# Two layers of attention on Trainium2: bias rows broadcast in two parts, and probabilities times V turned round in four column tiles

## The chip, the cores and the metric

The kernel runs on the 8 cores of one Trainium2 chip, each with 4 of the 32 sequences; the cores don't talk to each other. The metric is the device time of the slowest core in microseconds, the median of several runs.

## The reference

Two layers work on x of 32 x 128 x 512 float32, with 16 heads of 32. Each normalizes its rows, forms q, k and v with 512x512 weights, mixes v over the tokens, normalizes the result y, scales and shifts it by values from a condition vector of 1024 (a 1024x1024 product, "film"), applies silu, multiplies by a 512x512 weight OW and adds x and a bias.

```
layer 0:  q = softmax over the head's 32 channels; k = softmax over the tokens (masked tokens out)
          attn = k^T v per head;  y = q attn
layer 1:  att = softmax(q k^T + mask);  v = (xn @ v_w + v_b) * mask;  y = att v
both:     e = silu(emb) @ emb_w + emb_b;  scale, shift = split(e)
          x = x + silu(layer_norm(y) * (1 + scale) + shift) @ out_w + out_b
```

## The kernel before

A **unit** u is one layer of one pair of sequences: units 0 and 1 are layer 0 of pairs 0 and 1, units 2 and 3 layer 1 of them; s is the sequence in the pair. Each engine has its program written out by hand; semaphores join them. The order is that of the calls at the end of each engine's block, and the diff moves calls there. Products with weights are made from a rounded upper part and a lower part (hi and lo), three products instead of one.

- **The weight stream.** SyncE loads 32 pieces of 512 KB (`load`, L333) into a ring of four slots. A piece is asked for when its slot has been read: by ScalarE (`upper`, L513) and VectorE or GpSimd (`lower`, L431) for the weights KW, QW, VW, OW, by TensorE for the pieces of the film product (`embed`, L1010). `embed` is called four times per layer with two pieces each. Its products have 32 columns of weights and go to four tiles of the array, side by side.
- **The bias rows.** `wide` has 4 rows of 512: the v bias of layer 0, that of layer 1, and the two output biases. ScalarE broadcasts them to 128 partitions in one DMA (L661). VectorE's `v_read_out` uses the first two, GpSimd's `bias_res` (L417) adds the last two to `res`, which holds x.
- **Layer 1's attention.** The 16 heads are taken in chunks of 4 (C = 4 chunks per sequence, 8 per pair). `rough` and `maxima` (VectorE, L1343) find row maxima, `turn_max` and `split_shift` make shifts of them. `scores(p, n)` makes a chunk of 128x512 keys by queries (L1078, L1082), `expose(p, n)` (ScalarE, L621) its exponentials `prob`, and `times_v(p, n)` (L1103) the product with v. There, each head's prob is the weight operand and v the moving one, with a column of ones behind each head's 32, so that the sum of the probabilities comes out as column 33; three heads' columns (99) are moved, and two thirds are overwritten later. In the loop, `times_v` follows `scores` two chunks later.
- **Behind it.** `y_read_out` (VectorE, L1366 to L1378) divides by the sums and takes statistics, `y_root` (GpSimd) the root, `y_norm` normalizes, `turn_y` (TensorE, L956) transposes, `z_form`, `tanh`, `u_form`, `u_upper`, `u_lower` make silu, `out_rows` (L989, L994) multiplies by OW (for unit 2, sequence 0, split in `out_begin` and `out_end`), `out_add` (L1416) adds `res`, and SyncE stores. The last unit does this in two parts per sequence.

A float32 product appears in the records of TensorE as two, a transpose or a product of rounded parts as one.

## Time and profile before

| | us |
|---|---|
| median of 3 runs | 186.27 (185.01 to 186.54) |
| profiled execution, device time | 184.46 |
| its span on the slowest core (core 5) | 182.9 |
| spans of the 8 cores | 179.5 to 182.9 |
| TensorE busy on core 5 | 171.1 |
| VectorE, ScalarE, GpSimd busy | 121.7, 85.4, 61.7 |
| DMA moved on core 5 | 23.37 MB, mean 128 GB/s |

The device time has 1.56 us more than the span of the slowest core. All times of rows count from the start of the core's span, and are those of core 5 where no other is named.

### The profile page before, as it was taken

Reading aid. Unit: us, or ns where it says so; the run is one execution under the profiler, and the core shown is the slowest. Engines: PE = TensorE matmul, PEld = TensorE weight load, DVE = VectorE, ACT = ScalarE, POOL = GpSimd, SP = SyncE. Lnnn points to the kernel's source line nnn. Section 1 sums busy time; section 2 is a strip of 40 time slices with the busy share of each in tenths; the row PEclk is TensorE's granted clock in tenths of the full one; section 3 lists DMA queues with packets and bytes.
Section 4 is the critical chain, followed back from the end, with each engine's and each line's share of the span. In section 5 each row is a group of like instructions: output and inputs, shape, how many; then the busy total and the mean of one; then the engine's idle time right before and its main releaser. Section 6 shows DMA issues by size and latency. Waiting matters only on the chain.

```text
span 182.9 us, 3626 instructions; the slowest of 8 cores (179.5 to 182.9 us)
## 1 busy us (share of the span) xinstructions
PE 171.1 (94%) x1104; PEld 140.2 (77%) x1104; DVE 121.7 (67%) x281; ACT 85.4 (47%) x130; POOL 61.7 (34%) x98
## 2 busy tenths in 40 slices
PE   5889999599997999899999999999999999999893
PEld 5889757377985788789697587789999757879681
DVE  5679899555486996799597497503328896034781
ACT  4789927065667282951452042656134400535250
POOL 7600398900298634050632221037261202001100
PEclk9999999879999999999999999999999999999999
DMA  5896899578533410307786890000004370100013
GB/s 137 254 288 197 250 256 276 200 245 216 231 111 124 161 68 0 113 5 254 205 238 234 167 271 20 0 0 4 0 0 115 70 163 2 57 4 0 0 61 115
DMA packets 12477, 23.37 MB, mean 128 GB/s; under 512 B 1189, under 2 KB 7333, under 8 KB 12330
## 3 DMA queue, kind: packets, MB, share of 16 engines
q1 hardware_dynamic: 12024, 22.04, 40.6%
q10 hardware_dynamic: 434, 1.10, 2.6%
q8 instruction: 9, 0.15, 0.3%
q14 instruction: 10, 0.08, 0.2%
HBM read 18.94 MB, written 1.05 MB: 109 GB/s over the span
## 4 chain that ended last, share of the span: by engine, by line
PE 55%; DVE 11%; issue 9%; ACT 8%; DMA 8%; POOL 5%; ACTq 1%; DVEq 1%; POOLq 0%; SPq 0%
PE bank_a L827 6%; PE bank_b L827 6%; DMA raw<-stream 4%; DMA cols_sb<-cols 4%; PE bank_y L1103 4%; POOL w_lo L431 4%; PE bank_t L1010 4%; PE bank_b L1078 3%; PE bank_a L1078 3%; PE bank_t L1103 3%; PE bank_y L989 2%; PE bank_y L956 2%; ACT q_wide L637 2%; ACT w_hi L513 2%; DVE yz L1392 2%
## 5 line engine op out<-in xcount | busy, mean ns | idle before, releaser
L431 POOL TENSOR_TENSOR w_lo<-raw,w_hi 128x512 fp32r<-128x512 f32 x18 | 23.3, 1324 | 38.4 <-ACT w_hi L513 20.7
L513 ACT CAST w_hi<-raw 128x1024 fp32r<-128x1024 f32 x16 | 16.2, 1044 | 3.5 <-DMA raw<-stream 2.3
L437 POOL TENSOR_TENSOR v<-v,cols_sb 128x512 f32<-128x512 f32 x4 | 4.5, 1118 | 27.6 <-DVE v L1313 27.6
L827 PE MATMUL bank_a<-xT_hi,w_hi 128*128 128x256 f32 x48 | 12.5, 293 | 0.2 <-issue 0.2
L1392 DVE TENSOR_SCALAR yz<-bank_y,film 128x128 f32<-128x128 f32 x28 | 9.5, 405 | 4.4 <-PE bank_y L956 4.4
L827 PE MATMUL bank_a<-xT_hi,w_lo 128*128 128x256 f32 x48 | 12.0, 283 | 0.0
L621 ACT ACTIVATE prob<-bank_a,score_off 128x512 f32<-128x512 f32 x8 | 5.4, 687 | 13.6 <-PE bank_a L1082 13.6
L400 POOL TENSOR_TENSOR y_rstd<-y_moments,eps 128x1 f32<-128x1 f32 x8 | 1.6, 196 | 27.5 <-DVE y_moments L1378 27.5
L417 POOL TENSOR_TENSOR res<-res,wide_rows 128x512 f32<-128x512 f32 x8 | 10.5, 1334 | 0.0
L1010 PE MATMUL bank_t<-raw,cond_pad 128*32 128x512 f32 x64 | 8.5, 615 | 2.0 <-DMA raw<-stream 2.0
L1366 DVE RECIPROCAL y_sum<-bank_y 128x16 f32<-128x16 f32 (+1 forms) x5 | 1.2, 236 | 13.4 <-PE bank_y L1103 13.4
L827 PEld LDWEIGHTS bank_a<-xT_hi,w_hi 128*128 128x128 f32 x48 | 9.2, 191 | 1.2 <-issue 1.2
L756 PE MATMUL bank_a<-ident 128*128 128x128 f32 x56 | 8.1, 313 | 1.9 <-POOL ident L447 1.9
L756 PEld LDWEIGHTS bank_a<-ident 128*128 128x128 f32 x56 | 7.8, 227 | 1.9 <-issue 1.9
L1329 DVE SCALAR_TENSOR_TENSOR kT<-bank_a,cols_sb,kT 128x256 fp32r<-128x256 f32 x8 | 3.5, 481 | 8.6 <-ACT kT L601 8.6
L827 PEld LDWEIGHTS bank_a<-xT_hi,w_lo 128*128 128x128 f32 x48 | 9.2, 191 | 0.0
L595 ACT CAST u_hi<-yz 128x512 fp32r<-128x512 f32 (+1 forms) x10 | 5.3, 535 | 8.2 <-DVE yz L1401 8.2
L534 ACT ACTIVATE yz<-yz,y_shift,y_rstd 128x512 f32<-128x512 f32 x6 | 4.9, 815 | 8.7 <-POOL y_shift L407 8.7
L1103 PE MATMUL bank_y<-v,prob 128*128 128x99 f32 x64 | 8.7, 279 | 0.0
L621 ACT ACTIVATE prob<-bank_b,score_off 128x512 f32<-128x512 f32 x8 | 5.5, 689 | 6.8 <-PE bank_b L1082 6.8
L1260 DVE TENSOR_TENSOR w_lo<-raw,w_hi 128x1024 fp32r<-128x1024 f32 x7 | 8.5, 1253 | 0.0
L1103 PE MATMUL bank_t<-v,prob 128*128 128x99 f32 x64 | 8.2, 276 | 0.0
(240 smaller groups left out, 498.9 us busy)
## 6 DMA issues: line engine op xcount, KB each, us to landing
raw<-stream SPq DMA_DIRECT2D x32, 512.0 KB, 5.7
q_wide<-qT SPq DMA_DIRECT2D x8, 256.0 KB, 5.3
wide_rows<-wide ACTq DMA_DIRECT2D x1, 1024.0 KB, 8.7
k_wide<-kT SPq DMA_DIRECT2D x8, 128.0 KB, 2.9
out<-res SPq DMA_DIRECT2D x4, 256.0 KB, 2.0
res<-x SPq DMA_DIRECT2D x2, 256.0 KB, 3.4
res<-x SPq DMA_DIRECT2D x1, 512.0 KB, 10.3
cols_sb<-cols ACTq DMA_DIRECT2D x1, 46.0 KB, 7.4
```

Of the source, the lines that this page charges most:

```text
L417: nc.gpsimd.tensor_tensor(out=res[:, pair(u), s], in0=res[:, pair(u), s], in1=wide[:, n], op=ALU.add).then_inc(res_biased, 1)
L431: nc.gpsimd.tensor_tensor(out=w_lo[:, m, 2 * h + j], in0=raw[:, slot_of(i), j * D:(j + 1) * D], in1=w_hi[:, m, 2 * h + j].bitcast(F32), op ...
L513: nc.scalar.copy(w_hi[:, m, 2 * h:2 * h + 2].rearrange("p c d -> p (c d)"), raw[:, slot_of(i)]).then_inc(w_upper, 1)
L595: nc.scalar.copy(u_hi[:, s, at], z[:, s, at]).then_inc(uhi_done, 1)
L621: nc.scalar.activation(prob[:, n % 4].rearrange("p h t -> p (h t)"), chunk_bank[n % 4], ACT.Exp, bias=score_off[:, k:k + 1]).then_inc(exp_ ...
L756: nc.tensor.matmul(bank_a[:, 1, 0:P], ident[:], ident[:], start=True, stop=True)
L827: return nc.tensor.matmul(out, w[:, m, c, f * P:(f + 1) * P], x[:, c].rearrange("p s t -> p (s t)"), start=start, stop=stop)
L1010: last = nc.tensor.matmul(bank_t[tile * DH:(tile + 1) * DH, 0], cond_pad[:, k + j, :], raw[:, slot_of(pieces[j]), h * D:(h + 1) * D], star ...
L1078: nc.tensor.matmul(bank, kT[:, ks, c, s, :], q_wide[:, qs, c, s].rearrange("p h t -> p (h t)"), start=(k == 0), stop=False)
L1103: last = nc.tensor.matmul(bank[:, c // 2, k * V1:(k + WIDE) * V1], prob[:, n % 4, h, :], v1[:, s, c * HC + h:c * HC + h + WIDE, :].rearran ...
L1260: nc.vector.tensor_tensor(out=w_lo[:, m, 2 * h:2 * h + 2].rearrange("p c d -> p (c d)"), in0=raw[:, slot_of(i)], in1=w_hi[:, m, 2 * h:2 * ...
L1392: last = nc.vector.tensor_scalar(z[:, s, c], z_bank(u, s, c), film[:, layer(u), 0, c, n:n + 1], film[:, layer(u), 1, c, n:n + 1], ALU.mult ...
```

## The change

1. **Bias rows.** ScalarE broadcasts row 0 of `wide` where it broadcast all four, and rows 1 to 3 later, behind its second cast of OW. Who reads rows 1 to 3 waits for a new semaphore. `bias_res(0)` and `bias_res(1)` move later on GpSimd.
2. **The product with v.** Now v of a head (128x32) is the weight operand and prob (128x128) the moving one. The four heads of a chunk go to four column tiles, rows 32h to 32h+31 of the output. That makes y transposed: channels by queries. The column of ones is gone; for two chunks at a time, products of prob with a one-hot column (`one_hot`) put the sums of head h into row 32h (first chunk) and 32h+1 (second). ScalarE copies the 128x384 of two chunks to SBUF (`yT_copy`), and TensorE transposes each 128x128 of it back into the same PSUM (`turn_back`). `y_read_out` of layer 1 waits for that and finds the sums in the transposed third block.
3. **Order.** `y_norm(2, 1)`, `turn_y(2, 1)`, `z_form(2, 1)` and what follows from them move behind their neighbours, `out_begin(2, 0)`, `out_end(2, 0)` and `turn_y(3, 0)` behind the last `times_v`.

```diff
-        v1 = sb("v1", [P, 2, H + WIDE - 1, V1])
+        v1 = sb("v1", [P, 2, H, DH])
+        one_hot = sb("one_hot", [P, 2 * DH])
...
+        def half_bank(s, b):
+            return (bank_y, bank_t)[s][:, b, 0:3 * T]
+        yT = xt[:, 0:6 * T].rearrange("p (b n) -> p b n", b=2)
...
             k_scale(0, 0)
             k_scale(0, 1)
-            bias_res(0)
-            bias_res(1)
             pool.wait_ge(film_done, 1)
             lower(0, OW, 0)
             lower(0, OW, 1)
...
             lower(1, KW, 0)
+            bias_res(0)
             lower(1, KW, 1)
             k_scale(1, 0)
             k_scale(1, 1)
             root(2, 0)
             root(2, 1)
+            bias_res(1)
             pool.wait_ge(xlo_done, 6)
...
-                need(act, pv_done, 8 * p + n - 3)
+                need(act, pv_done, (8 * p + n - 4) // 2 + 1)
...
+            def yT_copy(u, s, part=0):
+                act.wait_ge(xlo_done, 2 * UNITS)
+                act.wait_ge(pv_done, 4 * pair(u) + 2 * s + (part + 1 if parts_of(u) > 1 else 2))
+                need(act, y_back, 2 * pair(u) + s * parts_of(u))
+                at = slice(part, part + 2 // parts_of(u))
+                nc.scalar.copy(yT[:, at], (bank_y, bank_t)[s][:, at, 0:3 * T]).then_inc(yT_copied, 1)
...
-            act.dma_start(wide[:].rearrange("p n d -> p (n d)"),
-                          wide_dram.rearrange("(a n) d -> a (n d)", a=1).broadcast_to([P, 4 * D])).then_inc(wide_in, 16)
+            act.dma_start(wide[:, 0], wide_dram[0:1].broadcast_to([P, D])).then_inc(wide_in, 16)
...
             upper(0, OW, 1)
+            act.dma_start(wide[:, 1:4].rearrange("p n d -> p (n d)"),
+                          wide_dram[1:4].rearrange("(a n) d -> a (n d)", a=1).broadcast_to([P, 3 * D])).then_inc(wide_rest_in, 16)
...
                 pe.wait_ge(exp_done, 8 * p + n + 1)
+                bank, k = half_bank(s, c // 2), c % 2
                 for h in range(HC):
-                    k = (c % 2) * HC + h
-                    last = nc.tensor.matmul(bank[:, c // 2, k * V1:(k + WIDE) * V1], prob[:, n % 4, h, :],
-                                            v1[:, s, c * HC + h:c * HC + h + WIDE, :].rearrange("p h d -> p (h d)"),
-                                            start=True, stop=True)
-                last.then_inc(pv_done, 1)
+                    rows_of_h = slice(h * DH, (h + 1) * DH)
+                    nc.tensor.matmul(bank[rows_of_h, k * T:(k + 1) * T], v1[:, s, c * HC + h, :], prob[:, n % 4, h, :],
+                                     start=True, stop=True)
+                if k == 1:
+                    for j in range(2):
+                        for h in range(HC):
+                            rows_of_h = slice(h * DH, (h + 1) * DH)
+                            last = nc.tensor.matmul(bank[rows_of_h, 2 * T:3 * T], one_hot[:, DH - j:2 * DH - j], prob[:, (n + j - 1) % 4, h, :],
+                                                    start=(j == 0), stop=(j == 1))
+                    last.then_inc(pv_done, 1)
+
+            def turn_back(u, s, part=0):
+                pe.wait_ge(yT_copied, tail_count(u, s, part) - 2 * PAIRS)
+                for b in range(part, part + 2 // parts_of(u)):
+                    for k in range(3):
+                        last = nc.tensor.transpose(half_bank(s, b)[:, k * T:(k + 1) * T], yT[:, b, k * T:(k + 1) * T], ident[:])
+                last.then_inc(y_back, 1)
...
+                    dve.wait_ge(y_back, count - 2 * PAIRS)
+                    src = (bank_y, bank_t)[s][:, at, 0:2 * T].rearrange("p b (h d) -> p b h d", d=DH)
```

TensorE's rows at the end of pair 1's score loop, before: scores of chunk 6, product of chunk 4, scores of 7, product of 5, then turn_y(3, 0) and the last two products.

```order
L1078 MATMUL bank_b<-q_wide,kT 128x512 x3
L1082 MATMUL bank_b<-shift_rows,pick 128x128 x4
L1103 MATMUL bank_t<-v,prob 128x99 x4
L1078 MATMUL bank_b<-q_wide,kT 128x512 x3
L1082 MATMUL bank_b<-shift_rows,pick 128x128 x4
L1103 MATMUL bank_t<-v,prob 128x99 x4
L956 MATMUL bank_y<-ident,yz 128x128 x4
L1103 MATMUL bank_t<-v,prob 128x99 x8
```

The same place after (L1106 and L1110 are the scores, L1132 the product with v, L1138 the sums, L1147 the transposes back, L994 out_begin):

```order
L1110 MATMUL bank_b<-shift_rows,pick 128x128 x4
L1132 MATMUL bank_t<-prob,v 32x128 x4
L1147 MATMUL bank_y<-ident,xt 128x128 x6
L1106 MATMUL bank_b<-q_wide,kT 128x512 x3
L1110 MATMUL bank_b<-shift_rows,pick 128x128 x4
L1132 MATMUL bank_t<-prob,v 32x128 x4
L1138 MATMUL bank_t<-prob,one_hot 32x128 x8
L1132 MATMUL bank_t<-prob,v 32x128 x8
L1138 MATMUL bank_t<-prob,one_hot 32x128 x8
L1147 MATMUL bank_t<-ident,xt 128x128 x3
```

The six transposes of sequence 0 stand ahead of the scores of chunk 7, and turn_y(3, 0) has left the place. TensorE's rows between the rough scores and the scores of pair 1, before (L790 ends v_rows(3, 1), L966 to L975 are out_begin and out_end of unit 2, sequence 0, L1066 is turn_max):

```order
L790 MATMUL bank_t<-w_hi,xT_lo 128x512 x4
L966 MATMUL bank_y<-w_hi,u_hi 128x512
L966 MATMUL bank_y<-w_lo,u_hi 128x512
L966 MATMUL bank_y<-w_hi,u_hi 128x512
L966 MATMUL bank_y<-w_lo,u_hi 128x512
L1066 MATMUL bank_b<-ident,shift_q 32x128
L972 MATMUL bank_y<-w_hi,u_hi 128x512
L972 MATMUL bank_y<-w_lo,u_hi 128x512
L972 MATMUL bank_y<-w_hi,u_hi 128x512
L972 MATMUL bank_y<-w_lo,u_hi 128x512
L975 MATMUL bank_y<-w_hi,u_lo 128x512 x4
L1078 MATMUL bank_a<-q_wide,kT 128x512 x3
```

And after (L818, L1094, L984 and L1106 are v_rows, turn_max, turn_y(2, 1) and the scores):

```order
L818 MATMUL bank_t<-w_hi,xT_lo 128x512 x4
L1094 MATMUL bank_b<-ident,shift_q 32x128
L984 MATMUL bank_y<-ident,yz 128x128 x4
L1106 MATMUL bank_a<-q_wide,kT 128x512 x3
L1110 MATMUL bank_a<-shift_rows,pick 128x128 x4
```

The 12 products of out_begin and out_end have left this place for the tail, and the four transposes of turn_y(2, 1) have come.

## Rows read from the trace of the kernel before

**Rows 1.** The page: the span, and TensorE's busy time, share and instructions.

```profile
span 182.9 us, 3626 instructions; the slowest of 8 cores (179.5 to 182.9 us)
...
PE 171.1 (94%) x1104; PEld 140.2 (77%) x1104; DVE 121.7 (67%) x281; ACT 85.4 (47%) x130; POOL 61.7 (34%) x98
```

**Rows 2.** Timeline, TensorE, core 5: start us, length, shape, count [idle before, releaser].

```profile
25.49 1.06 PE L1010 MATMUL bank_t<-raw,cond_pad 128*32 128x512 f32 x8
...
34.23 1.07 PE L1010 MATMUL bank_t<-raw,cond_pad 128*32 128x512 f32 x8 [2.01 <-DMA raw<-stream]
...
43.54 0.39 PE L827 MATMUL bank_a<-xT_hi,w_hi 128*128 128x256 f32 x1
```

**Rows 3.** Timeline, TensorE, core 4.

```profile
32.45 1.07 PE L1010 MATMUL bank_t<-raw,cond_pad 128*32 128x512 f32 x8 [0.51 <-DMA raw<-stream]
...
40.15 0.39 PE L827 MATMUL bank_a<-xT_hi,w_hi 128*128 128x256 f32 x1
```

**Rows 4.** Timeline, TensorE, core 2.

```profile
25.53 1.07 PE L1010 MATMUL bank_t<-raw,cond_pad 128*32 128x512 f32 x8
...
32.29 1.07 PE L1010 MATMUL bank_t<-raw,cond_pad 128*32 128x512 f32 x8
...
41.59 0.38 PE L827 MATMUL bank_a<-xT_hi,w_hi 128*128 128x256 f32 x1
```

**Rows 5.** Spans of the cores and mean granted clock.

```profile
core 2: 181.8 us, clock 1.000
```

**Rows 6.** Windows, core 5: busy us per engine, granted clock, DMA share, GB/s.

```profile
20.00:34.00 14.00, 12.22 (x54) 8.25 (x52) 12.95 (x29) 7.65 (x11) 11.85 (x14) 1.00 0.99 278
```

**Rows 7.** Timeline of layer 1, VectorE and TensorE, core 5.

```profile
147.22 1.27 DVE L1343 TENSOR_REDUCE shift_q<-bank_b 128x4 f32<-128x512 f32 x2
...
173.51 0.63 PE L956 MATMUL bank_y<-ident,yz 128*128 128x128 f32 x4 [0.89 <-DVE yz L1382]
```

**Rows 8.** DMA issues: count, KB each, median us to landing.

```profile
wide_rows<-wide ACTq DMA_DIRECT2D x1, 1024.0 KB, 8.7
```

**Rows 9.** Timeline, GpSimd, core 5.

```profile
49.18 5.06 POOL L431 TENSOR_TENSOR w_lo<-raw,w_hi 128x512 fp32r<-128x512 f32 x4 [12.30 <-DVE film L1438]
...
66.99 2.04 POOL L422 TENSOR_TENSOR k_exp<-k_exp,k_inv 128x512 f32<-128x512 f32 x2 [4.76 <-DVE k_inv L1292]
```

**Rows 10.** The chain of waits, core 5: start us, us on the chain, what.

```profile
89.07 1.85 PE bank_t L1010 x16
...
97.65 1.81 PE bank_y L989 x8
...
100.38 0.99 PE bank_t L1010 x8
101.38 2.04 PE bank_y L989 x8
...
112.65 0.87 PE bank_y L766 x8
...
129.68 1.76 PE bank_t L1103 x16
...
155.27 0.76 PE bank_a L1078 x3
156.03 0.24 PE bank_a L1082 x4
...
157.25 0.92 PE bank_y L1103 x8
...
159.13 0.92 PE bank_y L1103 x8
...
179.82 0.69 DVE res L1416
```

**Rows 11.** Timelines of TensorE's weight loads and of ScalarE, core 5.

```profile
34.20 0.19 PEld L1010 LDWEIGHTS bank_t<-raw,cond_pad 128*32 128x32 f32 x8 [2.40 <-issue]
...
40.92 1.01 ACT L563 COPY q_expT<-bank_a 128x1024 f32<-128x1024 f32 x1 [0.94 <-PE bank_a L928]
```

More of the change, by code:

```diff
@@ L33 @@
 V1 = DH + 1
-WIDE = 3
 EC = E // P
@@ L436, in v_mask @@
                 n = MASK1 + 2 * p + s
-                nc.gpsimd.tensor_tensor(out=v1[:, s, 0:H, 0:DH], in0=v1[:, s, 0:H, 0:DH],
+                nc.gpsimd.tensor_tensor(out=v1[:, s], in0=v1[:, s],
                                         in1=cols[:, n:n + 1].unsqueeze(2).broadcast_to([P, H, DH]),
@@ L732, in _ @@
             k_upper(1, 0)
-            y_norm(2, 1)
+            yT_copy(2, 1)
             k_upper(1, 1)
             q_upper(1, 0)
+            y_norm(2, 1)
+            q_upper(1, 1)
             tanh(2, 0)
-            q_upper(1, 1)
-            tanh(2, 1)
             u_upper(2, 0)
-            u_upper(2, 1)
             for n in range(2 * C):
                 expose(1, n)
+                if n == 1:
+                    tanh(2, 1)
+                if n == C:
+                    u_upper(2, 1)
+                if n == C + 1:
+                    yT_copy(3, 0, 0)
+                    yT_copy(3, 0, 1)
+            yT_copy(3, 1, 0)
+            yT_copy(3, 1, 1)
             for s in range(2):
@@ L1181, in _ @@
                     times_v(0, n - 2)
+                if n == 2 * C - 2:
+                    turn_back(2, 0)
             k1(1, 0)
@@ L1186, in _ @@
             k1(1, 1)
+            turn_back(2, 1)
             q1(1, 0)
+            q1(1, 1)
             turn_y(2, 0)
-            turn_y(2, 1)
-            q1(1, 1)
             v_rows(3, 0)
@@ L1197, in _ @@
             v_rows_end(3, 1)
-            out_begin(2, 0)
             turn_max(1)
-            out_end(2, 0)
+            turn_y(2, 1)
             for n in range(2 * C):
@@ L1204, in _ @@
                     times_v(1, n - 2)
-            turn_y(3, 0)
+                if n == 2 * C - 2:
+                    turn_back(3, 0, 0)
+                    turn_back(3, 0, 1)
             times_v(1, 2 * C - 2)
             times_v(1, 2 * C - 1)
+            turn_back(3, 1, 0)
+            out_begin(2, 0)
+            turn_back(3, 1, 1)
+            out_end(2, 0)
+            turn_y(3, 0)
             out_rows(2, 1)
@@ L1310, in v_read_out @@
                 else:
-                    dve.wait_ge(v_cleared, 1)
-                    need(dve, pv_done, 8 * pair(u))
-                    nc.vector.tensor_tensor(out=v1[:, s, 0:H, 0:DH], in0=v_bank(u, s).rearrange("p (h d) -> p h d", h=H),
-                                            in1=bias.rearrange("p (h d) -> p h d", h=H), op=ALU.add).then_inc(v_read, 1)
+                    dve.wait_ge(wide_rest_in, 16)
+                    need(dve, pv_done, 4 * pair(u))
+                    nc.vector.tensor_tensor(out=v1[:, s].rearrange("p h d -> p (h d)"), in0=v_bank(u, s),
+                                            in1=bias, op=ALU.add).then_inc(v_read, 1)
             def attn_blocks(p, s):
@@ L1590, in _ @@
             k_lower(1, 0)
+            k_lower(1, 1)
             y_read_out(2, 1)
-            k_lower(1, 1)
             q_lower(1, 0)
+            q_lower(1, 1)
             z_form(2, 0)
-            z_form(2, 1)
-            q_lower(1, 1)
+            v_read_out(3, 0)
             u_form(2, 0)
-            v_read_out(3, 0)
-            u_form(2, 1)
             u_lower(2, 0)
-            u_lower(2, 1)
             for n in range(2 * C):
@@ L1604, in _ @@
             split_shift(1)
+            z_form(2, 1)
             v_read_out(3, 1)
-            out_add(2, 0)
+            u_form(2, 1)
+            u_lower(2, 1)
             y_read_out(3, 0, 0)
@@ L1610, in _ @@
             y_norm(3, 0)
-            z_form(3, 0)
             y_read_out(3, 1, 0)
             y_read_out(3, 1, 1)
+            z_form(3, 0)
+            out_add(2, 0)
             u_form(3, 0, 0)
@@ L1618, in _ @@
             u_lower(3, 0, 1)
+            out_add(2, 1)
             z_form(3, 1)
-            out_add(2, 1)
             u_form(3, 1, 0)
```

36 lines of the change are left out of this document (22 added, 14 removed).

## The prediction

> **What bounds the kernel now.** I read the page first: TensorE is busy 171.1 of 182.9 us on the slowest core, and the spans lie between 179.5 and 182.9 [rows 1]. What shortens TensorE's work or its idle time shortens the kernel. So next the other cores, to see what makes the slowest one slow: TensorE's timeline of three of them. The four embedding products of layer 0 (L1010) need pieces of the weight stream. Core 5 waits 2.01 us for one at the second product and comes to the first product behind the fourth (L827) at 43.54 us [rows 2]; core 4 waits 0.51 and is there at 40.15 [rows 3]; core 2 is there at 41.59 [rows 4]. From there to the end core 5 needs 139.4 us and core 2 needs 140.2 (spans 182.9 and 181.8 [rows 1, 5]). The spread of the cores is made before 44 us, by transfers: from 20 to 34 us the DMA engines of core 5 are 0.99 busy [rows 6]. Layer 1 is another thing. There TensorE works almost without a gap until 173.5 us, where it waits 0.89 us for a normalized y [rows 7].
>
> **Bias rows in two parts.** ScalarE issues the broadcast at about 21 us; its 1024 KB take 8.7 us to land [rows 8], right in the full stretch. Only the first quarter is needed for v of layer 0. The change leaves 256 KB there and moves 768 KB behind ScalarE's second cast of OW, past 40 us. At 278 GB/s [rows 6] 768 KB are 2.8 us of transfer time that go from ahead of the pieces TensorE waits for. How much idle time is there to win? Without a wait, the second product starts 6.76 us after the first (core 2 [rows 4]), and L827 7.70 us after the second (core 4 [rows 3]), 14.46 in sum. Core 5 can thus be at L827 at 25.49 + 14.46 = 39.95, 3.59 earlier, and core 2 at 39.99, 1.60 earlier. Their spans become 179.3 and 180.2; the slowest of the chip is then core 2, where it was core 5 with 182.9: **-2.7 us**. The bounds are 0 (these bytes are not what sets the landing) and -3.6 (core 5's whole loss, with the other cores' later differences gone too). I take -2.7, since the bytes removed are worth 2.8 us, as much as the waits seen.
>
> What else this edit moves costs 0. The second issue stands on ScalarE's queue ahead of three clears and casts that wait for TensorE; it is one DMA issue, and if that cover were gone it would delay the cast of KW by its own length, a few tenths. The 768 KB must land before GpSimd adds them to res, 10 us or more later, where 1024 KB took 8.7 under full load. GpSimd's four additions leave a place behind which the engine idled 12.30 us, until film is ready, so nothing is won. Two of them now stand between the halves of KW's lower parts, ahead of k_scale, which had 4.76 us of idle time ahead of it [rows 9]; they are about 2.7 us, so nothing is lost. Were that cover gone, k_scale and the transposes of k behind it would be late by up to 2.7 us. The other two stand behind root(2, 1), ahead of a wait for xT_lo.
>
> **The products with v, turned round.** Before: one chunk has 4 products, 8 records of 99 columns, 0.92 us in the chain; the period of scores and product is 1.88 (157.25 to 159.13), of scores alone 0.76 + 0.24 = 1.00, so a chunk costs 0.88. Two chunks in one go cost 1.76 [rows 10]. After: a chunk has 4 products into four column tiles (8 records of 128 columns), and every second chunk 8 more (16 records) for the row sums. The only such work in this trace is the embedding product: 16 records in 1.85 us, 8 in 0.99. So one round over the four tiles (4 records of 512 columns) is 0.43, and 0.13 stays fixed. The 8 records of L989 behind it take 2.04 us, where the same 8 take 1.81 behind a full-width product [rows 10]: 0.23 more. One visit to the tiles costs 0.36 beside its rounds. A round of 128 columns is a quarter of 0.43, 0.107; 8 full-width fp32 records of 128 columns take 0.87, 0.109 each [rows 10], and I use that. Bounds of a round: 0.107, and 0.24, if each of its four records costs the 0.06 that the shortest records of the trace cost (0.24/4, bf16 [rows 10]). I stay at the low end, since the embedding product is the nearest row. An even chunk has 2 rounds: 0.36 + 0.22 = 0.58. An odd one has 6: 0.36 + 0.65 = 1.01. A pair costs 1.59 where it cost 1.76: -0.17, three times in each loop. The last pair goes in one visit: for pair 0 it is 0.36 + 0.87 = 1.23, -0.53; for pair 1, directly behind chunk 5, 0.87, -0.89. Added are 12 transposes per pair of sequences, 12 x 0.109 = 1.31. TensorE's work changes by -0.51 - 0.53 + 1.31 = +0.27 in pair 0 and by -0.09 in pair 1. **The turning round saves TensorE nothing**: 64 rounds (7.0 us), 13 visits (4.7) and 24 transposes (2.6) cost what 16 chunks did (14.1).
>
> Can instructions start that fast? In a round 8 of them, 4 loads and 4 products, must start in 0.109 us. The row of loads at the restart behind the 2.01 us wait shows 8 loads within 0.19 us, the last one's own length included, and products start among them [rows 11]: they can. The Trainium skill ("TensorE: Matmul & The Clock Gate", section Back-to-back issue gap) says that the sequencer's own decode takes about 62 ns per matmul and binds when the array work is shorter; by that 256 records would be 15.9 us where the sum has 7.0. The trace speaks against it: eight loads there leave no 62 ns for each.
>
> ScalarE gets 6 copies out of PSUM. From 1.01 us for 128x1024 [rows 11] I take 0.8 for 128x768 and 0.5 for 128x384. In the loop they stand behind an exponential, start at the end of an odd product, and 1.5 us of scores and product lie ahead of the transposes that wait for them: 0. VectorE reads the turned y in another layout at the same size: 0.
>
> **The new order**, walked in the times of the trace before. In pair 0 the loop gives -0.51 and its transposes +0.65, the last pair -0.53, the second transposes +0.65, and one turn_y (0.44) moves back: v_rows(3, 0) starts 0.2 us earlier. On VectorE one z_form, u_form and u_lower stand ahead of the maxima, not two of each. The maxima began at 147.22 [rows 7] and end 4.8 us later; the chain q_lower, z_form, tanh, u_form, cast, u_lower of sequence 0 alone lets them begin 0.8 us earlier. They end at 151.2, and the split shift is ready at 152.5. TensorE lacks the 12 products of out_begin/out_end(2, 0) (2.76 us at 0.23 each), is done with v_rows at 150.2 and idles 1.7 us. The scores start at 152.5 where they did at 154.2. Loop: 8 x 1.00 + 3 x 1.59 + 0.65 = 13.4, last pair 0.87: the products end at 166.8. The tail on TensorE: turned-back y 0.65, out_begin/out_end(2, 0) 2.76, turn_y 0.44, out_rows(2, 1) 2.76, turn_y 0.44, two out_rows 5.52, in sum 12.6: 179.4, if nothing waits. On VectorE the last z_form now stands behind two out_add (0.69 each [rows 10]); behind it come tanh, u_form and cast, and u_hi of the last sequence is ready about 0.7 us after TensorE wants it. TensorE ends at 180.1 and the last out_add starts at 180.2, where it started at 179.82 [rows 10]: **+0.35 us**. The 0.89 us wait for the normalized y goes; late next is this u_hi.
>
> **Sum.** -2.7 + 0.35 = -2.35. The profiled execution took 184.46 us with its 182.9 of span; it becomes 182.1, -1.27%. The median of the three runs is 186.27, 1% above that execution; the ratio gives **183.9 us**. About 1% (1.9 us) is what a measurement of this kernel can tell from no change.
>
> **Rivals.** (B) The relief does not reach TensorE. A piece is asked for only when its slot of the ring is free; if the release of slots and latency set the landing, core 5 stays at 43.5 and only the +0.35 counts: 186.6. Against it: the full engines, and waits that fall on another piece on each core. Chance 0.20. (C) Short rounds don't overlap: every record costs 0.06, for one issue, load or write port. 256 x 0.06 = 15.4 instead of 7.0, +8.4: **192.3, slower**. It sits in the 13 visits and decides from (7.0 + 2.35)/256 = 37 ns a record on. For it: no round under 0.43 us is in the trace, so a weight load always had time there. Against: the row of starts. By the 62 ns of the Trainium skill (the same page and section) it would be 192.8. Chance 0.10. (D) The gap ahead of the scores and the tail cost more than walked, since y of the last unit goes through copy, transposes and one long VectorE queue: four hand-overs late by 0.5 each, +2: 185.9. Chance 0.10. (E) More is won: the first term is 3.6, and half of the idle 1.7 us before the scores closes: 182.1. Chance 0.13. The forecast has 0.47.
>
> **Numbers.** The forecast lies 0.5 us below the 1% mark (184.4), so two thirds of its 0.47 are faster, 0.32; with E 0.13 and a little of D 0.47. Within 1%: 0.15 + 0.20 + 0.06 = 0.41. Slower: C and a little of D, 0.12. The time is 183.9; the range holds the spread of the forecast, B, D and E and leaves C out: 181.6 to 187.6.
>
> **What will show it.** L827 behind the fourth embedding product at 39.7 to 40.3 on all cores and no wait of L1010 over 0.3 us: the first term. A pair of chunks with its scores in 3.6 us: the second; over 4.2, rival C. Some 1.7 us idle before the scores of pair 1 and under 1 us before the last out_rows: the third. I am wrong if core 5 or its like still comes at 43 us, if a round takes over 0.13, or if the transposes wait for ScalarE's copies.

## The result, and the profile after

The changed kernel takes 188.27 us (median of 4 runs, 188.01 to 189.37). Before took 186.41 beside it (median of 4, 185.01 to 187.38). The ratio is 1.013, 95% interval 1.008 to 1.019: 1.3% slower, where I had forecast 183.9 and faster. The time lies above the range.

Its page, core 7, against [rows 1]:

```profile
span 186.9 us, 3964 instructions; the slowest of 8 cores (182.7 to 186.9 us)
PE 170.8 (91%) x1256; PEld 135.1 (72%) x1256; DVE 121.7 (65%) x281; ACT 88.2 (47%) x136; POOL 61.7 (33%) x99
```

TensorE is busy as long as before; the span has grown by idle time. To find where, I cut the span of every core at products that both kernels have: the anchor of the prediction (the first product of `term` behind the fourth embedding product; L827 before, L855 after), the first embedding product of layer 1, and the first scores of pair 0 and pair 1. The numbers are start times read from the traces, medians over the 8 cores, us:

| | first embedding product | anchor | anchor to embedding, layer 1 | to scores of pair 0 | to scores of pair 1 | to the end | anchor to the end |
|---|---|---|---|---|---|---|---|
| before | 25.51 | 41.47 | 45.45 | 24.36 | 40.90 | 28.75 | 139.5 |
| after | 26.01 | 42.30 | 48.17 | 24.27 | 39.05 | 30.81 | 142.4 |

(Medians don't add up exactly.) The anchor did not move forward. **2.7 us are lost between 42 and 88 us**, in layer 0 of pair 1, where I had put no cost. The turned-round products and their tail, the last three stretches, cost what the old ones did: from the first scores to the end 69.66 before and 69.86 after.

TensorE's waits on core 0 show the loss. The columns are: us in total, times, longest us.

```profile
PE bank_b L794 <- ACT xt L538: 2.0, 1, 2.0
PE bank_b L1017 <- DVE q_exp L1350: 0.9, 1, 0.9
PE bank_a L1106 <- DVE shift_rows L1402: 0.6, 1, 0.6
```

The same three stand in the list of every core with the same lengths. Before, `turn_x(2, 1)` waited 0.5, and `out_rows(0, 1)`, the line L1017, not at all. The third is the idle time before the scores of pair 1; with 0.8 us more at L1094 (`turn_max`) it is 1.4 us, where 1.7 was forecast.

Who makes them wait is read from VectorE's and GpSimd's timelines. After, core 0, VectorE:

```profile
57.82 1.36 DVE L1447 TENSOR_SCALAR yz<-bank_y,film 128x128 f32<-128x128 f32 x4
59.11 1.68 DVE L1465 TENSOR_TENSOR u_lo<-yz,u_hi 128x512 fp32r<-128x512 f32 x1
60.71 1.78 DVE L1456 SCALAR_TENSOR_TENSOR yz<-z_tanh,yz 128x512 f32<-128x512 f32 x1
62.40 0.68 DVE L1347 TENSOR_REDUCE q_max<-bank_b 128x16 f32<-128x512 f32 x1
63.19 0.69 DVE L1350 TENSOR_TENSOR q_exp<-bank_b,q_max 128x512 f32<-128x512 f32 x1
```

The same place of before, which lies 1.37 us later on this core:

```profile
58.09 1.10 DVE L1401 SCALAR_TENSOR_TENSOR yz<-z_tanh,yz 128x512 f32<-128x512 f32 x1
59.19 1.36 DVE L1392 TENSOR_SCALAR yz<-bank_y,film 128x128 f32<-128x128 f32 x4
60.48 0.68 DVE L1410 TENSOR_TENSOR u_lo<-yz,u_hi 128x512 fp32r<-128x512 f32 x1
61.39 0.69 DVE L1401 SCALAR_TENSOR_TENSOR yz<-z_tanh,yz 128x512 f32<-128x512 f32 x1 [0.23 <-ACT z_tanh L589]
```

The same two instructions, `u_lower` of sequence 0 and `u_form` of sequence 1, take 1.68 and 1.78 us instead of 0.68 and 0.69. GpSimd after, and in the last line before, core 0:

```profile
55.99 2.99 POOL L424 TENSOR_TENSOR res<-res,wide_rows 128x512 f32<-128x512 f32 x2
58.94 2.99 POOL L438 TENSOR_TENSOR w_lo<-raw,w_hi 128x512 fp32r<-128x512 f32 x2
65.50 2.04 POOL L429 TENSOR_TENSOR k_exp<-k_exp,k_inv 128x512 f32<-128x512 f32 x2 [3.56 <-DVE k_inv L1342]
```

```profile
54.86 5.49 POOL L431 TENSOR_TENSOR w_lo<-raw,w_hi 128x512 fp32r<-128x512 f32 x4
```

Before, GpSimd's lower parts of KW end at 60.35, just as `u_lower` begins. With the additions between them they end at 61.93, that is 2.9 us later counted from the anchor, and the last two stand beside `u_lower` and `u_form`. Each of the four is held until one of the other engine is through: VectorE's pair gains 1.0 us each, GpSimd's pair takes 2.99 instead of the 2.54 that two take alone. Instructions of VectorE that read PSUM (`z_form`, 1.36 for four) take the same under the same work of GpSimd. Before shows one small case, which I passed over: 1.10 for `u_form` at 58.09, beside GpSimd. By the Trainium skill ("SBUF — State Buffer", section Who interferes with whom) a VectorE instruction with two SBUF inputs contends with a GpSimd one that reads SBUF, and the port pair that they share is an exclusive lock, so that the order of issue decides who waits. The trace agrees: `u_lower` gained 1.00 us, where one of GpSimd's takes 1.27 alone.

VectorE's queue is in order, so q_exp is late, `out_rows(0, 1)` waits 0.92 for bank_b, and what follows moves by 1.18. The next thing to slip is the root of `root(2, 1)`:

```profile
71.77 1.13 POOL L401 TENSOR_SCALAR x_shift<-moments,rstd 128x1 f32<-128x1 f32 x1 [0.17 <-POOL rstd L398]
```

It took 0.27 before, when it ran ahead of VectorE's 1.22 us L1260 (71.37 against 71.74). Now VectorE starts that instruction at 71.56, and one column of 128 numbers waits for it to end at 72.78, 0.86 us lost. Counted from the anchor, VectorE's statistics, which the root waits for, were 1.76 late already. So `x_norm(2, 1)` and the transposes behind it slip further than TensorE's own work did: 1.98 idle instead of 0.53, +1.45. In sum 1.18 + 1.45 = 2.63 of the 2.7.

Behind that gap TensorE's clock falls on cores 0, 1 and 5. Windows, core 0 (busy us and count of each engine, granted clock, DMA share, GB/s):

```profile
74.00:75.00 1.00, 0.93 (x5) 0.76 (x6) 0.00 (x0) 1.00 (x3) 1.00 (x2) 0.67 0.94 332
75.00:76.00 1.00, 1.00 (x6) 1.00 (x7) 0.98 (x2) 0.98 (x3) 0.35 (x1) 0.50 0.45 180
```

For 3.4 us the lower level (1.2 GHz) is granted. Yet cores 2, 3, 4 and 6 lose 2.6 without it, where cores 0, 1 and 5 lose 2.8. (On core 7 the 3.4 us at the lower clock came at 42.4 us, behind the wait for a piece shown below.)

**The pieces of the stream.** Pieces 12 and 13, for the fourth embedding product, are asked for by two issues that wait until the second product has freed their slots. Issue and last landing of piece 13, read from the DMA events of the traces, us:

```
core      0      1      2      3      4      5      6      7
before 34.08  33.84  33.87  33.81  34.03  35.81  34.45  34.02   issued
       40.52  40.34  40.46  39.51  38.21  40.86  40.34  39.44   landed
after  34.20  35.06  34.15  35.05  33.69  34.84  34.39  33.83   issued
       38.38  41.55  38.20  41.38  39.56  41.44  41.72  40.96   landed
```

The issue came 1.0 us earlier on core 5, 0.1 to 0.3 on cores 4, 6 and 7, and later on the others, and from there to the landing it is 4.2 to 6.6 us before and 4.1 to 7.3 after. Before, four cores wait ahead of the fourth product (0, 1, 2 and 6, 0.84 to 1.53 us), and after, six do (1 and 3 to 7, 0.83 to 1.92). After, core 7, which has the longest span:

```profile
32.24 1.06 PE L1038 MATMUL bank_t<-raw,cond_pad 128*32 128x512 f32 x8
35.30 1.06 PE L1038 MATMUL bank_t<-raw,cond_pad 128*32 128x512 f32 x8
41.10 1.06 PE L1038 MATMUL bank_t<-raw,cond_pad 128*32 128x512 f32 x8 [1.92 <-DMA raw<-stream]
42.09 0.39 PE L855 MATMUL bank_a<-xT_hi,w_hi 128*128 128x256 f32 x1
```

No wait before the second product (core 5 of before had 2.01 there [rows 2]), and 1.92 before the fourth.

Core 5 of before, the slowest, on which the forecast of the relief rests, lost more than waits. It reached its third product 4.32 us after the second, where core 4 took 2.89 (32.45 to 35.34), and it waited for no piece in between. Its line in the timeline, and the window from 34 to 38 us (granted clock, DMA share and GB/s at its end):

```profile
38.55 1.26 PE L1010 MATMUL bank_t<-raw,cond_pad 128*32 128x512 f32 x8
34.00:38.00 4.00, 3.77 (x23) 2.96 (x24) 1.60 (x4) 1.33 (x3) 2.88 (x3) 0.70 0.37 110
```

The granted clock is 0.70 of full speed in these four microseconds: behind the wait of 2.01 us the lower level is granted from 35.6 to 39.0 us. So of the 3.59 us that the prediction put down to transfers, 2.01 are a wait and some 1.4 the lower clock behind it.

**The turned-round products.** After, core 0, one pair of chunks of pair 0:

```profile
118.11 0.97 PE L1106 MATMUL bank_a<-q_wide,kT 128*128 128x512 f32 x3
119.24 0.43 PE L1132 MATMUL bank_y<-prob,v 128*32 128x128 f32 x8
119.60 0.97 PE L1106 MATMUL bank_a<-q_wide,kT 128*128 128x512 f32 x3
120.74 0.42 PE L1132 MATMUL bank_y<-prob,v 128*32 128x128 f32 x8
120.98 0.62 PE L1138 MATMUL bank_y<-prob,one_hot 128*32 128x128 f32 x16
121.53 0.73 PE L1106 MATMUL bank_b<-q_wide,kT 128*128 128x512 f32 x2
```

From 118.11 to 121.53 it is 3.42 us: 2.00 of scores and 1.42 of products, where I had 1.59. And in the chain of waits of core 5:

```profile
162.16 0.36 PE bank_y L1132 x8
162.52 0.44 PE bank_y L1138 x16
```

Sixteen records in 0.44 us are 0.11 for a round of four, and 28 ns for a record. Within a round the four start 7 ns apart, and the rounds start 0.11 us apart (core 5: 162.33, 162.44, 162.55, 162.66).

### The profile page after: what moved, and what is told of

Its sections match the earlier page's. It is cut to its first block, busy times and chain, and to the rows that moved or that the text cites. A ratio compares the mean times of both kernels' runs of the same rounds, so it can differ in the third digit from the quotient of the medians.

```text
span 186.9 us, 3964 instructions; the slowest of 8 cores (182.7 to 186.9 us)
## 1 busy us (share of the span) xinstructions
PE 170.8 (91%) x1256; PEld 135.1 (72%) x1256; DVE 121.7 (65%) x281; ACT 88.2 (47%) x136; POOL 61.7 (33%) x99
## 4 chain that ended last, share of the span: by engine, by line
PE 53%; DVE 16%; DMA 12%; issue 9%; POOL 4%; ACT 3%; SPq 1%; DVEq 1%; POOLq 0%; ACTq 0%
DMA raw<-stream 12%; PE bank_a L855 6%; PE bank_b L855 5%; PE bank_a L1106 4%; PE bank_t L1038 3%; PE bank_b L1106 3%; PE bank_a L813 3%; PE bank_y L1017 2%; DVE yz L1456 2%; DVE shift_q L1393 2%; POOL w_lo L438 2%; PE bank_a L876 2%; DVE yz L1447 2%; PE bank_y L1132 2%; PE bank_t L876 2%
## 5 line engine op out<-in xcount | busy, mean ns | idle before, releaser
L438 POOL TENSOR_TENSOR w_lo<-raw,w_hi 128x512 fp32r<-128x512 f32 x18 | 23.4, 1327 | 41.3 <-ACT w_hi L522 20.5
L855 PE MATMUL bank_a<-xT_hi,w_hi 128*128 128x256 f32 x48 | 13.5, 309 | 0.1
L855 PE MATMUL bank_a<-xT_hi,w_lo 128*128 128x256 f32 x48 | 12.9, 297 | 0.0
L444 POOL TENSOR_TENSOR v<-v,cols_sb 128x512 f32<-128x512 f32 x4 | 4.5, 1131 | 25.3 <-DVE v L1363 25.3
L855 PEld LDWEIGHTS bank_a<-xT_hi,w_hi 128*128 128x128 f32 x48 | 9.9, 205 | 1.5 <-issue 1.5
L855 PEld LDWEIGHTS bank_a<-xT_hi,w_lo 128*128 128x128 f32 x48 | 9.9, 207 | 0.0
L1465 DVE TENSOR_TENSOR u_lo<-yz,u_hi 128x512 fp32r<-128x512 f32 (+1 forms) x10 | 6.6, 680 | 5.0 <-ACT u_hi L604 5.0
L1456 DVE SCALAR_TENSOR_TENSOR yz<-z_tanh,yz 128x512 f32<-128x512 f32 (+1 forms) x10 | 7.1, 731 | 2.7 <-ACT z_tanh L598 2.6
L598 ACT ACTIVATE z_tanh<-yz 128x512 f32<-128x512 f32 (+1 forms) x10 | 5.2, 542 | 7.5 <-DVE yz L1447 7.5
L855 PE MATMUL bank_a<-xT_lo,w_hi 128*128 128x256 f32 x48 | 8.2, 295 | 0.1
L1106 PE MATMUL bank_a<-q_wide,kT 128*128 128x512 f32 x24 | 7.6, 425 | 0.6 <-DVE shift_rows L1402 0.6
```

What stands on the lines that cost most here:

```text
L438: nc.gpsimd.tensor_tensor(out=w_lo[:, m, 2 * h + j], in0=raw[:, slot_of(i), j * D:(j + 1) * D], in1=w_hi[:, m, 2 * h + j].bitcast(F32), op ...
L855: return nc.tensor.matmul(out, w[:, m, c, f * P:(f + 1) * P], x[:, c].rearrange("p s t -> p (s t)"), start=start, stop=stop)
L1106: nc.tensor.matmul(bank, kT[:, ks, c, s, :], q_wide[:, qs, c, s].rearrange("p h t -> p (h t)"), start=(k == 0), stop=False)
L1456: nc.vector.scalar_tensor_tensor(out=z[:, s, at], in0=z_tanh[:, s, at], scalar=1.0, in1=z[:, s, at], op0=ALU.add, op1=ALU.mult).then_inc(u ...
L1465: nc.vector.tensor_tensor(out=u_lo[:, s, at], in0=z[:, s, at], in1=u_hi[:, s, at].bitcast(F32), op=ALU.subtract).then_inc(ulo_done, 1)
```

## The experiments

The theory that I took to the chip, G: GpSimd's additions of pair 0, in their new place, cost the 2.7 us through VectorE; the relief of the transfers is worth next to nothing; the turned-round products cost nothing. Its rivals are named in the expectations.

**Each part alone.** First the bias edit without the rest, that is the kernel before with these changes:

```diff
-            act.dma_start(wide[:].rearrange("p n d -> p (n d)"),
-                          wide_dram.rearrange("(a n) d -> a (n d)", a=1).broadcast_to([P, 4 * D])).then_inc(wide_in, 16)
+            act.dma_start(wide[:, 0], wide_dram[0:1].broadcast_to([P, D])).then_inc(wide_in, 16)
...
             upper(0, OW, 1)
+            act.dma_start(wide[:, 1:4].rearrange("p n d -> p (n d)"),
+                          wide_dram[1:4].rearrange("(a n) d -> a (n d)", a=1).broadcast_to([P, 3 * D])).then_inc(wide_rest_in, 16)
```

and the additions moved as in the next diff below.

> The kernel before with the bias edit alone: the broadcast in two parts and GpSimd's additions to res in their new places; products with v, order and tail as before. Theory G (the additions behind film run beside VectorE's work on z and u of layer 0, stretch it, and TensorE waits 0.9 us in out_rows(0, 1) and 2.0 us in turn_x(2, 1) and then runs at the lower clock; the pieces of the fourth embedding product are asked for only at 34 us and gain nothing): from the anchor (first product of k0(1, 0) behind the fourth embedding product) to the end 142.1 us where before has 139.3 to 140.2, +2.4; ratio 1.013. Theory T (the loss sits in the turned-round products and their tail, the bias edit is free): 139.8 behind the anchor, ratio 1.000 or below. Prediction's own first term: ratio 0.985.

Measured: ratio 1.0125 (1.0079 to 1.0171), 142.8 behind the anchor. The bias edit alone is as slow as the whole change. Not all of it is the stretch of theory G, which has 2.7 us here too (48.11 from the anchor to the embedding product of layer 1). Another 0.4 us are in its tail: from the first scores to the end it takes 70.11 on its median core, where before takes 69.66. On every core VectorE starts its last addition 0.48 us behind the end of TensorE's last product, where this is 0.11 in before and after. What delays it stays open.

The rest without the bias edit, the changed kernel with those lines turned back:

> The changed kernel with the bias edit taken back: one broadcast of 1024 KB, additions to res ahead of the wait for film, as before; products with v turned round, order and tail as changed. Theory G: no stall of 2.0 us in turn_x(2, 1), 140.1 us from the anchor to the end (+0.3), ratio 1.002. Theory T: 142.2 us behind the anchor, ratio 1.013.

Measured: 0.9995 (0.9964 to 1.0027), 140.1 behind the anchor. On cores 1 and 3, which wait for no other piece behind the anchor, it is 139.4. Theory T falls.

**Place or landing.** One broadcast as before, only the additions moved:

```diff
-            bias_res(0)
-            bias_res(1)
             pool.wait_ge(film_done, 1)
...
             lower(1, KW, 0)
+            bias_res(0)
             lower(1, KW, 1)
...
             root(2, 1)
+            bias_res(1)
```

> The kernel before with one broadcast of 1024 KB as before, and only GpSimd's four additions to res moved to the places of the change. Theory G (where the additions run is all that counts): u_lo and yz of sequence 1 on VectorE take 1.7 us instead of 0.7, turn_x(2, 1) waits 2.0 us, +2.4 us behind the anchor, ratio 1.013. Theory L (the late landing of the 768 KB at 51 us is what delays): none of it, ratio 1.000.

Measured: 1.0102 (1.0054 to 1.015), 142.6 behind the anchor. All is there again with the old transfer; `u_lower` and `u_form` take 1.69 and 1.77 us. Its waits, core 1:

```profile
PE bank_b L766 <- ACT xt L529: 2.0, 1, 2.0
PE bank_b L989 <- DVE q_exp L1300: 0.9, 1, 0.9
```

Theory L, the late landing, falls for this loss. Of the four additions, those of pair 1 alone in their new place:

```diff
             bias_res(0)
-            bias_res(1)
...
             root(2, 1)
+            bias_res(1)
```

> The kernel before with only the two additions of pair 1 moved behind root(2, 1); those of pair 0 and the broadcast stay. Theory G0 (the loss comes from pair 0's additions alone, which push GpSimd's lower half of KW beside VectorE's u_lo and yz of layer 0): turn_x(2, 1) waits 0.5 us as before, 139.5 us behind the anchor, ratio 1.000. Theory G1 (the additions of pair 1 hold VectorE's work on xT too): half of the 3.1 us, 141.0 behind the anchor, ratio 1.008.

Measured: 0.9972 (0.9938 to 1.0006), 139.5 behind the anchor, and the wait is back at 0.5:

```profile
PE bank_b L766 <- ACT xt L529: 0.5, 1, 0.5
```

`u_lower` and `u_form` are back at 0.68 and 0.69. G0: the additions of pair 0 do it alone.

**The relief alone.** The kernel before with 256 KB of bias rows, row 0 in the place of all four:

```diff
-            act.dma_start(wide[:].rearrange("p n d -> p (n d)"),
-                          wide_dram.rearrange("(a n) d -> a (n d)", a=1).broadcast_to([P, 4 * D])).then_inc(wide_in, 16)
+            act.dma_start(wide[:, 0], wide_dram[0:1].broadcast_to([P, D])).then_inc(wide_in, 16)
...
-                    nc.gpsimd.tensor_tensor(out=res[:, pair(u), s], in0=res[:, pair(u), s], in1=wide[:, n], op=ALU.add).then_inc(res_biased, 1)
+                    nc.gpsimd.tensor_tensor(out=res[:, pair(u), s], in0=res[:, pair(u), s], in1=wide[:, 0], op=ALU.add).then_inc(res_biased, 1)
...
-                bias = wide[:, layer(u)]
+                bias = wide[:, 0]
```

> The kernel before with only 256 KB of bias rows loaded at all: row 0 stands for all four, so the outputs are not the reference's; every instruction on the engines is as before. It prices the relief of the transfers alone. Theory R (the pieces of the fourth embedding product are asked for only when the second one has freed their slots, at 33.4 to 34.5 us, and land 4.2 us or more later): most cores still wait 0.5 us or more for the fourth product, anchors 40.3 to 42.5, only a core like 5 gains; ratio 0.995 to 1.000. The prediction's first term: all anchors 39.7 to 40.3, ratio 0.985.

Measured: 0.9969 (0.9932 to 1.0005); anchors 39.6 to 43.4, median 40.66 (before 41.47); 139.6 behind it. Taking 768 KB away for good is worth 0.3%, within its uncertainty nothing, and one core still came at 43.4, behind a wait of 2.05 us for the fourth product and the lower clock that followed it. Of the four traces with the broadcast in one piece near 21 us the median anchors are 41.5, 41.6, 41.1 and 41.3; of four in which 768 KB went behind OW they are 42.3, 40.7, 41.7 and 41.1. The two groups don't differ.

**The lower clock.** Products on the identity fill TensorE's gap, ahead of `turn_x(2, 1)`:

```diff
             turn_x(2, 0)
+            pe.wait_ge(v_read, 4)
+            keep_warm(16)
             turn_x(2, 1)
```

> The changed kernel with 16 products of 128x128 on the identity (1.75 us) put into the gap of 2.0 us ahead of the transposes of turn_x(2, 1), results unused. Theory S (the granted clock, 0.5 for 3.4 us from 74 us on on cores 0, 1 and 5, costs little, since the work behind waits for VectorE's copies of attn anyway): cores without the lower clock lose the same, 142.0 to 142.6 behind the anchor; here 141.9 to 142.2, ratio 1.012. Theory C (the lower clock is a third of the loss): 141.4 behind the anchor, ratio 1.008.

Measured: 1.0167 (1.0108 to 1.0225), 143.2 behind the anchor on most cores: slower than either theory had it. I had mispriced my own filler: `v_times_k` starts 35.61 behind the anchor where the changed kernel has 34.45. Again with 8:

> As the run with 16 products on the identity, which took 3.2 us and overran the gap of 2.0 us by 1.2 (the earlier kernel priced a product at 0.11 us, that is one record, and an fp32 product has two), now with 8: 1.7 us. Theory S (the lower clock costs little, as VectorE's copies of attn are waited for anyway): no core at 0.5 near 74 us, all cores like those of the changed kernel without the lower clock, 142.0 to 142.4 behind the anchor. Theory C: 141.4 or less.

Measured: 1.0124 (1.0065 to 1.0183). No core shows the lower clock near 74 us, and 142.0 to 142.2 lie behind the anchor on seven of eight cores. Theory S: what the clock costs there is 1.04 us until the products of k1 (L855; core 0 against core 3 of the changed kernel: 37.66 and 36.62 behind the anchor), but only 0.26 are left at `q_times_attn`, since the cores that kept the clock wait for VectorE's copies on the way.

**The late request.** Until 99 us q_wide is only cleared, and some of its clears can come later. So pieces 12 and 13 get 8 KB per partition there, and five clears (4.84 us of ScalarE) stand behind the casts of OW, where three stood:

```diff
+            own = sb("own", [P, 2, 2 * D], c=c)
...
             def load(i):
+                if i in OWN:
+                    sp.dma_start(place_of(i), stream[i]).then_inc(own_in[i - OWN[0]], 16)
+                    return
...
-            for c in range(C):
+            for c in range(1, C):
                 clear_wide(q_wide[:, 1, c])
...
-            clear_wide(q_wide[:, 0, C - 1])
...
+            act.wait_ge(emb_used, EC // 2)
-            for c in range(C - 1):
+            for c in range(C):
                 clear_wide(q_wide[:, 0, c])
+            clear_wide(q_wide[:, 1, 0])
```

> The kernel before with the two pieces of the fourth embedding product (12 and 13 of the stream) loaded to 8 KB per partition of their own, so that they are asked for behind piece 11 at 28 to 29 us and not at 34; two clears of q_wide move behind that product. Theory R (it is the late request that makes the fourth product wait): no wait ahead of the fourth product, anchors 39.7 to 40.5 but for a core that waits at the second product; median 41.5 becomes 40.2, ratio 0.992. Theory F (the DMA engines are full, bytes decide): the pieces land as late as before or hold up pieces 8 to 11, ratio 0.998 to 1.005.

Measured: 0.9956 (0.9924 to 0.9989). No core waits ahead of the fourth product; the anchors are 39.8 to 41.4, median 40.38. Theory R for the anchor. Behind it 140.8 instead of 139.5, since on six cores TensorE now waits 0.7 to 1.9 us for a piece at the embedding products of layer 1, and between the first of these and the scores stand 25.50 us where 24.36 stood. In this one execution that gives back what the anchor gained. The same with the turned-round products and the bias as before:

> The products with v turned round and the new order, the bias rows handled as before, and pieces 12 and 13 in a place of their own. If the parts add up: ratio of the turned-round part alone 0.9995 times that of the place of their own: theory R 0.992, theory F 0.998 to 1.005; 140.1 us behind the anchor in both.

Measured: 0.9963 (0.9927 to 0.9998), 183.89 us against 184.82. Anchors 39.4 to 42.6, median 40.68, 139.75 behind it. On core 0 nothing waits for a piece, and the fourth product starts 0.8 us ahead of the earliest of before (39.15, core 4):

```profile
31.69 1.06 PE L1053 MATMUL bank_t<-raw,cond_pad 128*32 128x512 f32 x8
34.59 1.06 PE L1053 MATMUL bank_t<-raw,cond_pad 128*32 128x512 f32 x8
38.39 1.06 PE L1053 MATMUL bank_t<-own,cond_pad 128*32 128x512 f32 x8
```

Both beat the kernel before by hardly more than their uncertainty, and the changed one, at 1.013, clearly.

**The bias in two parts, with pair 0's additions back in GpSimd's idle time.** For that the 768 KB must come earlier:

```diff
             x_upper(1)
+            act.dma_start(wide[:, 1:4].rearrange("p n d -> p (n d)"),
+                          wide_dram[1:4].rearrange("(a n) d -> a (n d)", a=1).broadcast_to([P, 3 * D])).then_inc(wide_rest_in, 16)
...
+            bias_res(0)
             pool.wait_ge(film_done, 1)
```

> The changed kernel with the 768 KB issued behind ScalarE's x_upper(1) (36 us) instead of behind OW, so that GpSimd can add pair 0's bias in its idle time ahead of film as the kernel before did; pair 1's additions stay behind root(2, 1). Theory G0 (only the place of pair 0's additions counts): turn_x(2, 1) waits 0.5 us, 140.1 us behind the anchor like turn_only, anchors about those of few_bytes to before (40.7 to 41.5); ratio 0.998 to 1.002. Theory L (a late transfer costs wherever the additions run): additions wait for the 768 KB past 46 us, the lower halves of OW and KW start up to 2 us late; 141 to 142 behind the anchor, ratio 1.008.

Measured: 1.0096 (1.0056 to 1.0137), and a surprise in the trace: the wait of `turn_x(2, 1)` is back at 0.5 to 0.6 on all cores, as G0 says, and another one stands in its place. Core 0:

```profile
PE bank_y L984 <- ACT yz L543: 2.4, 1, 2.4
PE bank_b L794 <- ACT xt L538: 0.6, 1, 0.6
```

`turn_y(0, 0)` waits for `y_norm(0, 0)`, 1.1 to 3.0 us on the eight cores, where it was 1.1 on all. Pieces 14 and 15, issued 1.0 and 1.4 us behind the 768 KB, land late, at 45.57 and 47.53 on core 0 (42.60 and 43.85 before), but `y_norm` does not wait for them. The timelines of core 0:

```profile
44.77 2.51 POOL L424 TENSOR_TENSOR res<-res,wide_rows 128x512 f32<-128x512 f32 x2 [12.97 <-DMA wide_rows<-wide]
46.17 1.14 DVE L1490 TENSOR_TENSOR film_shift<-emb,cols_sb 128x16 f32<-128x16 f32 x1
48.17 5.05 POOL L438 TENSOR_TENSOR w_lo<-raw,w_hi 128x512 fp32r<-128x512 f32 x4 [0.89 <-DVE film L1493]
54.59 0.81 ACT L543 ACTIVATE yz<-yz,y_shift,y_rstd 128x512 f32<-128x512 f32 x1 [1.21 <-POOL y_shift L414]
```

GpSimd's additions of pair 0 wait for the 768 KB and run from 44.77 to 47.28, beside the small two-input instructions with which VectorE makes film. One of these takes 1.14 us, where it took 0.17 before. GpSimd's lower parts of OW start when film is ready, the roots of y stand behind them, and `y_norm` waits for the root while ScalarE is idle. Counted from the anchor, film is 1.29 late on core 0 and `turn_y(0, 0)` 1.28; on every core the two agree within 0.02 (0.3 to 1.9 us late on cores 0 to 4 and 7, nothing on core 6, whose additions end before film begins; on core 5 it is the lower clock at 43.3 us that makes film late). It is the mechanism of theory G in another place. Theory L had the direction, and the landing matters in so far as it says when the additions run. On cores 0, 2 and 7 the lower clock follows the wait and costs another 1.6 us. With pieces 12 and 13 in a place of their own:

> The turned-round products and new order, pieces 12 and 13 in a place of their own, the bias rows in two parts with the 768 KB issued at 36 us, pair 0's additions ahead of film, pair 1's behind root(2, 1). Theory R: with the 768 KB behind the embedding pieces and those asked for at 28 us, no wait ahead of the fourth product and less ahead of the second and third: median anchor 40.1, 140.0 behind it, ratio 0.992. Theory F (bytes in the queue only shift): same as with one broadcast, ratio 0.996.

Measured: 1.0063 (1.0029 to 1.0097). The anchors are the best of all, median 39.99, seven of eight below 40.6: R. But cores 1, 3, 5 and 6 lose 1.2 to 3.4 us behind it. They wait at the same place (3.1 us for yz on core 5, 2.4 on core 1), and here OW's pieces do count. Core 3, ScalarE and GpSimd:

```profile
47.23 4.84 ACT L669 ACTIVATE q_wide<-zero 128x1024 fp32r<-128x1024 f32 x5
51.97 1.97 ACT L537 CAST w_hi<-raw 128x1024 fp32r<-128x1024 f32 x2
53.85 0.81 ACT L558 ACTIVATE yz<-yz,y_shift,y_rstd 128x512 f32<-128x512 f32 x1
52.28 0.26 POOL L429 TENSOR_SCALAR y_shift<-y_moments,y_rstd 128x1 f32<-128x1 f32 x1 [0.17 <-POOL y_rstd L425]
```

The root is ready at 52.54, but ScalarE comes to `y_norm` only at 53.85. Its second cast of OW began at 46.28, when the piece had landed, and five clears and two casts stand behind it. On cores 3, 5 and 6 the lower clock follows, 1.5 to 1.6 us. And with the old products:

> The same handling of pieces and bias rows with the products, order and tail of the kernel before. If turning the products round is worth nothing (+0.4 us by the turn_only run), this one stands 0.2% ahead of the run beside it: ratio 0.990 to 0.992.

Measured: 1.0103 (1.0053 to 1.0154); anchors 39.3 to 40.6, 140.0 to 144.8 behind them. Both expectations of a gain missed. What the earlier anchor wins is lost behind it: the 768 KB run ahead of OW's pieces, and GpSimd's additions wait for them. Here four cores wait 2.4 to 3.4 us at that place. This kernel is slower than the run beside it (186.41 against 185.77 us), when turning the products round is worth nothing. The traces place the difference: from the first scores to the end it takes 70.3 to 70.6 on all cores, 70.36 on the median one, and the other 69.68. Half of that is again VectorE's last addition, 0.46 us behind TensorE's last product where the other has 0.11. The two kernels that have the old products with the bias in two parts show this, and no other; why stays open.

## Why the prediction was wrong

- **The relief, -2.7 us: wrong.** The step that failed is "I take -2.7, since the bytes removed are worth 2.8 us, as much as the waits seen". Bytes that leave the queue before 30 us help pieces that are queued then, 8 to 11. Half of the cores waited ahead of the fourth product, whose pieces are asked for at 34 us and land 4 us or more later, though the DMA engines are only 0.30 to 0.92 busy from 33 to 35 us. With all 768 KB gone four cores still wait 0.5 to 2.05 us there, the median anchor moved by 0.8 us and the time by 0.3%. Rival B named this with 0.20. Its "against", full engines and waits on another piece per core, had the numbers for it in view: no issue time had been set beside a landing. And "as much as the waits seen" misread core 5: of its 3.59 us, 2.01 were a wait and 1.4 the lower clock behind it. The floor that I worked out (14.46 us from the first product to L827) was right: the run with pieces of their own and the 768 KB behind `x_upper(1)` has 14.44 between its medians, and 14.35 on its quickest cores.
- **"What else this edit moves costs 0": wrong, +2.7 us.** This step failed in the other direction. "Ahead of k_scale, which had 4.76 us of idle time ahead of it ... so nothing is lost": the cover was there (3.56 of it is left on core 0), but it covers GpSimd. The work that paid was VectorE's, beside which the lower parts of KW now run that the additions push: 1.00 and 1.09 us on `u_lower` and `u_form`, then 0.86 on the root. No rival named it. The prediction named a loss of up to 2.7 if the cover were gone; the size came by chance, from another cause.
- **The start.** The first embedding product is 0.5 us later in the profile after, behind weights that landed later. Not so in the other traces with the same code there (25.3 in the one with the bias edit alone): one execution's luck, as are 0.3 of the anchor.
- **The products with v, "saves TensorE nothing": right, a bit better.** A round is 0.11 as taken; a visit is cheaper (1.42 less 8 rounds is 0.27 for each of two, where I had 0.36), a pair of chunks is 3.42 us with its scores where I had 3.6. Rival C is out, and with it the 8.4 us: the chain has 0.44 us for sixteen records, and no wait of the transposes for ScalarE's copies appears. The 62 ns per matmul of the Trainium skill ("TensorE: Matmul & The Clock Gate", section Back-to-back issue gap), which the prediction quoted, stand there for a sequencer with its hardware decode off; they would be 0.99 us for these records, and the trace does not show them.
- **The new order, +0.35 us: measured 0.0.** From the first scores to the end 69.66 with the turned-round products and the bias as before, 69.66 before. The scores of pair 1 come 1.86 us earlier against those of pair 0 (forecast 1.7), the end of it is 1.87 later. The idle 1.4 us before these scores was forecast at 1.7. The 0.7 us wait for the last u_hi does not appear; the last wait of TensorE is 0.3, for the normalized y at the last `turn_y`, where 0.89 stood and I had put nothing.
- Sum of what the runs show: +2.7 from the additions, 0 from the products and the order, some +0.8 of the start and the anchor that other executions don't have. In times: bias edit alone 1.0125, the rest alone 0.9995, together 1.0134. The parts add up less neatly than that looks, as the bias edit alone has the 0.4 us at its end that the whole change has not.

## What to carry to other kernels

Work that is moved on GpSimd is not free because GpSimd idles: look at what VectorE does beside the new place, and at what is pushed there with it; VectorE's two-input instructions on SBUF and GpSimd's work held each other up there for most of an instruction, and one that reads PSUM did not. Before a transfer is taken out of a full stretch, set the issue and the landing of the pieces that are waited for side by side: one that is asked for late is helped by an earlier request (no core waited ahead of the fourth product then), and less by fewer bytes (four cores still did). In the time of this kernel the two can't be told apart: 0.9956 and 0.9969. A transfer that is moved lands on somebody else's queue, and what waits for it moves too: with the 768 KB at 36 us OW's pieces were the next in line, and GpSimd's additions came to stand beside VectorE's film. And before a core's delay is put down to a transfer, look at its granted clock behind the wait.

## What the runs showed of the hardware

- VectorE's instructions of 128x512 fp32 with both inputs in SBUF (`tensor_tensor`, `scalar_tensor_tensor`) take 0.68 and 0.69 us alone and took 1.68 and 1.78 beside GpSimd's of the same size. Tiny ones wait as long: GpSimd's of 128x1 took 1.13 instead of 0.27 beside one of VectorE's of 1.22, and VectorE's of 128x16 took 1.14 instead of 0.17 beside two additions of GpSimd (2.51).
- TensorE's fp32 products into four column tiles, 128 columns each, follow each other at 28 ns a record on average (16 in 0.44 us): four start 7 ns apart, and the next four 0.11 us after them.
- A piece of 512 KB took 4.1 us from issue to last landing on one core and 7.3 on another of the same execution (piece 13, asked for within 0.3 us of each other).
- The lower clock came on three of eight cores behind a gap of 2.0 us, for 3.4 us each time (on five of eight in the run with the additions alone moved), and on none at that place when 1.7 us of the gap were filled. It cost 0.2 us there, where VectorE was waited for anyway, and 1.5 to 1.6 us where TensorE had no other wait (core 0 of the run with the 768 KB at 36 us: 2.9 us lost up to layer 1, 1.3 of it at `turn_y(0, 0)`).
